# A fused state-space layer on one core: GpSimd's order of products, the first tick, the chunk changes and the feed-forward tiles are rearranged

**Profiler page.** How to read it: one execution, slowest core, us unless ns; L and a number is a source line. 1 busy time by engine, 2 the same in 40 slices (tenths; PEclk the granted TensorE clock), 3 DMA queues, 4 the chain that set the end, 5 groups by cost and what they waited for, 6 DMA issues and landing times.

```text
span 2630.5 us, 19717 instructions
## 1 busy us (share of the span) xinstructions
PE 2324.0 (88%) x5404; PEld 989.5 (38%) x5404; DVE 2102.1 (80%) x2547; ACT 1295.0 (49%) x2306; POOL 1999.6 (76%) x869
## 2 busy tenths in 40 slices
PE   7996999999997899999998899999995788888789
PEld 4542433343343333343333333333332333333334
DVE  4432888988896999999998789888998999999801
ACT  4641555555554555555555355545554544544300
POOL 0001888898887989999998888888888999999800
PEclk9997999999998999999999899999997899999989
DMA  4434232222235533333338323323325311211233
GB/s 148 151 141 157 92 101 96 94 75 94 87 101 182 212 117 117 110 107 109 117 111 294 109 96 109 115 94 109 104 88 206 103 54 63 73 59 60 80 132 116
DMA packets 137581, 301.32 MB, mean 115 GB/s; under 512 B 22208, under 2 KB 38848, under 8 KB 133376
## 3 DMA queue, kind: packets, MB, share of 16 engines
q1 hardware_dynamic: 137472, 300.07, 33.6%
HBM read 228.18 MB, written 71.70 MB: 114 GB/s over the span
## 4 chain that ended last, share of the span: by engine, by line
DVE 29%; PE 28%; POOL 21%; ACT 9%; issue 9%; DMA 2%; SPq 0%; DVEq 0%; ACTq 0%; POOLq 0%
POOL hb L1233 12%; DVE da L1081 11%; POOL hb L1221 9%; PE ps L520 8%; DVE ps L1110 7%; PE ps L603 6%; PE ps L621 6%; ACT da L844 5%; DVE hb L1081 5%; PE ps L588 4%; DVE hb L1098 3%; PE da L520 2%; DVE xc L1050 2%; ACT L856 1%; PE ps L487 1%
## 5 line engine op out<-in xcount | busy, mean ns | idle before, releaser
L1221 POOL TENSOR_TENSOR hb<-dtu,bb 128x1024 f32<-128x1024 f32 x512 | 1198.9, 2357 | 48.8 <-DVE dtu L1066 48.8
L844 ACT ACTIVATE da<-ndt,aex 128x512 f32<-128x512 f32 x1024 | 682.9, 686 | 959.4 <-DVE hb L1098 612.8
L1233 POOL TENSOR_TENSOR hb<-hb,cb 128x1024 f32<-128x1024 f32 x352 | 828.8, 2355 | 263.8 <-ACT states L851 201.7
L603 PE MATMUL ps<-hb,idt 128*128 128x512 f32 x1024 | 509.4, 632 | 147.1 <-POOL hb L1233 128.4
L1081 DVE TENSOR_TENSOR_SCAN hb<-da,hb 128x512 f32<-128x512 f32 x384 | 454.0, 1210 | 138.6 <-ACT da L844 75.0
L621 PE MATMUL ps<-yb,wo 128*128 128x512 f32 x1024 | 482.1, 626 | 74.9 <-DVE xo L1132 49.6
L1110 DVE TENSOR_TENSOR ps<-ps,hb 128x512 f32<-128x512 f32 x512 | 348.3, 680 | 76.0 <-PE ps L603 50.4
L1081 DVE TENSOR_TENSOR_SCAN hb<-da,states,hb 128x512 f32<-128x512 f32 x320 | 392.3, 1267 | 17.6 <-ACT da L844 16.0
L520 PE MATMUL ps<-xn,wx 128*128 128x512 f32 x768 | 349.9, 609 | 15.8 <-issue 15.8
L603 PEld LDWEIGHTS ps<-hb,idt 128*128 128x128 f32 x1024 | 193.4, 197 | 432.8 <-issue 206.2
L520 PE MATMUL ps<-xn,wg 128*128 128x512 f32 x768 | 345.0, 599 | 0.9 <-ACT fo L779 0.9
(11 more groups left out here) (125 smaller groups left out, 1730.3 us busy)
## 6 DMA issues: line engine op xcount, KB each, us to landing
wx<-w_in SPq DMA_DIRECT2D x64, 512.0 KB, 3.7
wo<-w_o SPq DMA_DIRECT2D x64, 512.0 KB, 3.4
wg<-w_g SPq DMA_DIRECT2D x48, 512.0 KB, 3.7
u_d<-uo SPq DMA_DIRECT2D x64, 256.0 KB, 2.0
ui<-u_d SPq DMA_DIRECT2D x64, 256.0 KB, 3.2
bb<-bc_d SPq DMA_DIRECT2D x16, 1024.0 KB, 8.9
cb<-bc_d SPq DMA_DIRECT2D x16, 1024.0 KB, 6.9
sgi<-sg_d SPq DMA_DIRECT2D x64, 256.0 KB, 2.8
```

Of the source, the lines that this page charges most:

```text
L603: ins = mm(p_y, idt[:], hb[:, q, n, :], start=(q == 0 and n == 0), stop=(q == PE_U[c] - 1 and n == U - 1))
L844: f(da[:, n, :], ndt[:, gs % 2, :], ACT.Exp, scale=aex[:, gs % 2, k:k + 1]).then_inc(act_da, 1)
L1221: nc.gpsimd.tensor_tensor(hb[:, q], w, bb[:, q * U:(q + 1) * U, :], ALU.mult).then_inc(pool_b, 1)
L1233: nc.gpsimd.tensor_tensor(hb[:, q], hb[:, q], cb[:, q * U:(q + 1) * U, :], ALU.mult).then_inc(pool_c, 1)
```

**Old kernel.**

| | before |
|---|---|
| median of 3 runs | 2631.84 us (2620.45 to 2641.07) |
| profiled execution | 2632.68 us, span 2630.5 us |
| busy: TensorE, VectorE, GpSimd, ScalarE | 2324.0, 2102.1, 1999.6, 1295.0 us |
| mean granted TensorE clock | 0.948 of full |
| GpSimd product, B or C (128 x 1024) | 2357, 2355 ns, x512 and x352 |
| VectorE scan (128 x 512) | 1210 to 1280 ns, x1024 |
| exponential on ScalarE (128 x 512) | 686 ns, x1024 |
| chain that ended last | DVE 29%, PE 28%, POOL 21%, ACT 9%, issue 9% |
| one slot late in chunk 0, between two scans of the same unit | 753.92 to 790.74 us, so 36.8 us |

**Reference program.**

```python
xn = layernorm(x)
proj = xn @ W_in.T;  x_, gate = split(proj)              # 2 x 2048 columns
x_ = silu(conv_b + sum_j conv_w[:, j] * shift(x_, j))    # 4 taps
ts, Bm, Cm = split(x_ @ W_x.T)                           # 64, 16, 16; each rms-normed
dt = softplus(ts @ W_dt.T + b_dt);  A = -exp(A_log)
# for each token, channel d and state n:
state = state * exp(dt * A[n]) + (dt * x_) * Bm[n]
y = sum_n state[n] * Cm[n]
s = ((y + x_ * D) * silu(gate)) @ W_out.T
# feed-forward with a router over pairs of tokens (8 experts, rank 32)
z = xn @ A_ffn;  mix = router_weights(xn[:, :8 cols of W], z) @ LiMEs
g = silu(xn @ W.T + b + (z * mix) @ Bmat * 0.5)
out = x + s * g
```

**Patch.** GpSimd now does the products with C of units 0 to 2 without a B product between them, then B products 5 to 7 alternate with products 3 to 5, and then the B products of the next slot's units 0 to 4 follow. The save of unit 0 moves into `finish`, ahead of the second table load and of the exponentials of unit 1. In tick 16 the projection comes first, the gates come before the router's last products, and the feed-forward tile moves to tick 17 with a bank and a staging tile of its own. In tick 31 the gate of chunk 1 comes ahead of that of chunk 0, and the tokens of the next chunk are loaded ahead of a weight tile. One of four quarters of the output projection moves to the other tick where a new chunk begins.

```diff
--- before.py
+++ after.py
@@ -27,6 +27,7 @@
 NU = N // U
 PB = 4
 WS = 3
+AHEAD = 5
 UPB = NU // PB
 WX = KH * P
 WXW = SS + K_CONV + 1
@@ -88,7 +89,7 @@
 
 def has_f(t):
 
-    return MT <= t < 2 * MT or 2 * MT <= t < XT and t % 2 == 0
+    return MT < t < 2 * MT or 2 * MT <= t < XT and t % 2 == 0
 
 
 def n_f(t):
@@ -185,6 +186,9 @@
             if t < 2 * LN:
                 return (xn0 if t < LN else xn1)[:, :, t % LN * P:(t % LN + 1) * P]
             return lnt[t % 2]
+
+        def p_f(t):
+            return p_s0 if t == MT else p_s1
 
         def p_x(t):
             return ps[6 * (t % 2)] if t < MT else ps[0]
@@ -210,7 +214,7 @@
         p_tr = [(ps[1], ps[2]), (ps[4], ps[5])]
         p_zh = ps[7][0:RANK + E, 0:P]
         p_sc = [ps[h][0:NA, 0:TT * E].rearrange("p (a b) -> p a b", a=TT) for h in (7, 4)]
-        p_mix = [ps[4], ps[7]]
+        p_mix = [ps[7], ps[1]]
 
 
         s_const, s_eps = sem("s_const"), sem("s_eps")
@@ -330,6 +334,8 @@
                     c, i = f_of(gx)
                     sp.wait_ge(act_f, n_f(gx))
                     sp.dma_start(g_d[c, i], fo[:]).then_inc(st_g, 16)
+                if gx == LAG:
+                    sp.dma_start(g_d[0, 0], xo[:]).then_inc(st_g, 16)
 
             def store_out(no):
                 sp.wait_ge(dve_o, no + 1)
@@ -381,16 +387,19 @@
                         sp.wait_ge(st_y, 16 * (gs - 1))
                     load_gate(gs)
 
+                if t == MT - 2:
+                    for s in range(WS):
+                        load_s(s)
+                if t == MT:
+                    load_u(0)
+                    load_u(1)
+
 
                 if t % MT == 0 and MT <= t <= XT:
                     sp.wait_ge(dve_ssn, t // MT)
                     sp.dma_start(bc_d[t // MT - 1].rearrange("a (n t) -> (a n) t", n=N),
                                  ssn_zp[R:SS, (t // MT - 1) % 2, :]).then_inc(st_bc, 16)
                 if t == MT:
-                    for s in range(WS):
-                        load_s(s)
-                    load_u(0)
-                    load_u(1)
                     sp.wait_ge(st_bc, 16)
                     for n in range(PB):
                         load_b(0, n)
@@ -424,6 +433,13 @@
                     sp.wait_ge(act_fc, n_f(t))
                     i = (f_of(t)[1] + 1) % OT
                     sp.dma_start(wf[:], w_f[i]).then_inc(ld_f, 16)
+                if t % MT == MT - 1 and MT < t < XT - 1:
+                    sp.wait_ge(pe_g, t - MT + 1)
+                    sp.wait_ge(pe_f, n_f(t if t < 2 * MT else t - 1))
+                    for h in range(2):
+                        sp.wait_ge(ln_st[h], 16 * TT // 4)
+                    sp.wait_ge(st_zp, 16 * (NC - 2))
+                    load_xn(t // MT + 1)
                 if MT <= t < XT and t + 2 < XT:
                     sp.wait_ge(pe_g, t - MT + 1)
                     if t < 2 * MT:
@@ -431,14 +447,6 @@
                     load_g(t + 2)
                 if t < MT:
                     x_stores(t)
-                if t % MT == MT - 1 and MT < t < XT - 1:
-                    sp.wait_ge(pe_g, t - MT + 1)
-                    sp.wait_ge(pe_f, n_f(t if t < 2 * MT else t - 1))
-                    for h in range(2):
-                        sp.wait_ge(ln_st[h], 16 * TT // 4)
-                    sp.wait_ge(st_zp, 16 * (NC - 2))
-                    load_xn(t // MT + 1)
-
 
                 if t == OLAG - 2:
                     load_o(0, 0)
@@ -496,11 +504,13 @@
                     ins = mm(p_sc[1][:, t, :], z_t[:, anchors], limett, start=True, stop=True)
                 ins.then_inc(r_pe, 1)
 
-            def mixes():
+            def turned_weights():
                 pe.wait_ge(r_dve, 4)
                 for t in range(TT):
                     ins = nc.tensor.transpose(p_mix[t // 8][0:E, (t % 8) * NA:(t % 8 + 1) * NA], rt(5)[:, t, :], idt[0:NA, 0:NA])
                 ins.then_inc(r_pe, 1)
+
+            def mixes():
                 pe.wait_ge(r_act, 3)
                 for h in range(2):
                     ins = mm(p_mix[h][0:RANK, :], limet, w_t[:, h * T:(h + 1) * T], start=True, stop=True)
@@ -562,6 +572,8 @@
                     pe.wait_ge(ld_g[t % 2], 16 * ((t - MT) // 2 + 1))
                     if has_f(t):
                         pe.wait_ge(act_fc, n_f(t))
+                    elif t == MT:
+                        pe.wait_ge(r_zp, 1)
                     else:
                         pe.wait_ge(act_sg, t - MT)
                 ins = project(p_s1, wg[:, t % 2, :], xn1, part)
@@ -570,7 +582,9 @@
 
             def gate0(t):
                 pe.wait_ge(ld_g[t % 2], 16 * ((t - MT) // 2 + 1))
-                if t > MT:
+                if t == LAG:
+                    pe.wait_ge(act_fc, 1)
+                elif t > MT:
                     pe.wait_ge(act_sg0, t - MT)
                 project(p_s0, wg[:, t % 2, :], xn0, 0)
                 project(p_s0, wg[:, t % 2, :], xn0, 1).then_inc(pe_g0, 1)
@@ -578,16 +592,18 @@
             def feed_forward(t, part):
                 c, i = f_of(t)
                 src = xn0 if c == 0 else xn1
+                bank = p_f(t)
                 if part == 0:
                     pe.wait_ge(ld_f, 16 * n_wf(t))
                     if t == MT:
                         pe.wait_ge(ld_zp, 16 * 2)
+                        pe.wait_ge(act_sg0, 1)
                     else:
                         pe.wait_ge(act_sg, t - MT)
                 for k in range(KH // 2 * part, KH // 2 * (part + 1)):
-                    mm(p_s1, wf[:, k * P:(k + 1) * P], src[:, k, :], start=(k == 0), stop=False)
+                    mm(bank, wf[:, k * P:(k + 1) * P], src[:, k, :], start=(k == 0), stop=False)
                 if part == 1:
-                    mm(p_s1, wf[SS:P, KH * P:KH * P + P], zp[c % 2], start=False, stop=True).then_inc(pe_f, 1)
+                    mm(bank, wf[SS:P, KH * P:KH * P + P], zp[c % 2], start=False, stop=True).then_inc(pe_f, 1)
 
             def sums(gs, q):
                 c = gs // MT
@@ -637,15 +653,14 @@
                     if t == TT - LN + 1:
                         scores()
                 elif t == MT:
+                    x_first(t)
+                    x_second(t)
                     rows_of(t - 1)
-                    x_first(t)
                     mean_squares(0)
-                    x_second(t)
                     z_of(0)
+                    turned_weights()
+                    gate0(t)
                     mixes()
-                    feed_forward(t, 0)
-                    feed_forward(t, 1)
-                    gate0(t)
                     gate_part(t, 0)
                     gate_part(t, 1)
                 elif t < XT:
@@ -658,6 +673,9 @@
                     if t % MT == 0:
                         mean_squares(t // MT - 1)
                     sums(gs, 0)
+                    if t == LAG:
+                        feed_forward(t - 1, 0)
+                        feed_forward(t - 1, 1)
                     if has_f(t):
                         feed_forward(t, 0)
                         if t % MT == 0:
@@ -671,16 +689,19 @@
                     sums(gs, 2)
                     if t % MT > 0:
                         rows_of(t - 1)
-                    if t < 2 * MT:
+                    if t < 2 * MT - 1:
                         gate0(t)
                     if has_f(t):
                         gate_part(t, 0)
                         gate_part(t, 1)
+                    if t == 2 * MT - 1:
+                        gate0(t)
                     if t >= OLAG and j == 0:
                         quarter(no, 0)
                         quarter(no, 1)
+                    if t >= OLAG and (j == 1) == (no % OT == 0):
                         quarter(no, 2)
-                    elif t >= OLAG:
+                    if t >= OLAG and j == 1:
                         quarter(no, 3)
                 elif t == XT:
                     rows_of(t - 1)
@@ -771,16 +792,19 @@
                     act.wait_ge(st_u[t % 2], 16 * (t // 2))
                 f(uo[:, t % 2, :], xc[:], ACT.Silu).then_inc(act_u, 1)
 
+            def f_to(t):
+                return xo[:] if t == MT else fo[:]
+
             def f_copy(t):
                 act.wait_ge(pe_f, n_f(t))
                 act.wait_ge(ld_f, 16 * n_wf(t))
-                if n_f(t) > 1:
+                if t > LAG:
                     act.wait_ge(st_g, 16 * (n_f(t) - 1))
-                f(fo[:], p_s1, ACT.Identity, bias=wf[:, FW - 1:FW]).then_inc(act_fc, 1)
+                f(f_to(t), p_f(t), ACT.Identity, bias=wf[:, FW - 1:FW]).then_inc(act_fc, 1)
 
             def f_out(t):
                 act.wait_ge(act_fc, n_f(t))
-                f(fo[:], fo[:], ACT.Silu).then_inc(act_f, 1)
+                f(f_to(t), f_to(t), ACT.Silu).then_inc(act_f, 1)
 
             def gate0_out(t):
                 act.wait_ge(pe_g0, t - MT + 1)
@@ -851,15 +875,18 @@
                 nc.scalar.copy(states[:, m, q * U:(q + 1) * U],
```

(37 more changed lines are left out.)

**Effect.** Run time went down by 3.1%.

| | before | after |
|---|---|---|
| median | 2629.8 us (2620.45 to 2641.07) | 2546.11 us (2545.16 to 2546.16) |
| ratio | | 0.9689, 95% interval 0.9662 to 0.9716 |
| profiled span | 2630.5 us | 2543.9 us |
| busy: TensorE, VectorE, GpSimd, ScalarE | 2324.0, 2102.1, 1999.6, 1295.0 us | 2301.1, 2098.4, 2003.9, 1296.1 us |
| mean granted TensorE clock | 0.948 | 0.96 |

The account below looks back on a forecast made before the run. No single engine was taken as the bound: TensorE, VectorE and GpSimd run in a ring, each near its limit. Terms 18 + 14 + 25 + 8 + 17 + 7 = 89 us, 82 taken for overlap: 2550 us, range 2512 to 2592.

Parts of the forecast that it names:

- GpSimd's order removes waits, so chunk 1 gains 1 us a slot, 14 in all.: Chunk 1: GpSimd's order removes VectorE's waits for units and lets products with C follow their scans; 14 us gained.
- The bound given for that chunk: Chunk 1: only waits can go, at most about 18 us per 300.
- The slower path that I had named: Units formed ahead delay the next slot's first product, about 1 us in each of 64 slots: 2672 us; slower: 0.02.
- Chunk 0: 36.8 to 35.5 us a slot, 18 us.: Chunk 0: slots fall from 36.8 to about 35.5 us, gaining 18 us over 15 slots.
- The chain was named as gate, state, product with C, sums: Chunks 0 and 2: moving unit 0's save earlier takes 1.28 and 1.30 us off this chain.
- Chunk 2: 1.7 us a slot, 25 us.: Chunk 2: has the most slack, so 1.7 us a slot is gained, 25 us in all.
- Chunk 3: 0.6 us a slot, 8 us.: Chunk 3: 0.6 us a slot is gained, 8 us in all.
- the bound of the forecast: Last chunk: GpSimd is busy 289.1 of 300 us, so at most about 11 us per 300 can go.
- First tick 17 us, first chunk change 7 us.: First tick: gates fill TensorE's 13.99 us wait for z, 17 us; first chunk change: earlier token load, 7 us.

**Why the prediction was right, and where it was wrong.**

**The total.** 2550 us was forecast and 2546.1 measured. That it came so close is luck: 89 us were summed up and the two traces differ by 86.6, but chunk 0's slots gave 18 us more than their term and chunk 1 24 us less (it lost time), with chunk 2 and the first chunk change 3 us less each, chunk 3 5 us more, the first tick and the end of the run 2 us more each. The term for chunk 1, where only GpSimd's order was to act, has the wrong sign.

**The main cause.** Two groups of edits share the 83.7 us about equally. Rearranging the ticks and chunk changes alone took the kernel from 2629.6 to 2589.0 us, 40.6 us, of which 18.8 lie ahead of the first finished slot. The other 42.9 us are what the early save and GpSimd's new order give together: in the traces 33.7 us in chunk 0, 11.3 in chunk 2 and 13.3 in chunk 3, less 17.3 in chunk 1. In chunk 0, the largest part, they shorten a ring of waits: save of unit 0 on ScalarE, products with C on GpSimd, VectorE's additions and last products, exponentials, two table loads, save. The save now stands ahead of the second table load (1.28 us) and of two exponentials (1.30 us). This early save alone took the old kernel from 2629.6 to 2576.3 us (ratio 0.98, 0.9781 to 0.9819), and on top of the rearranged ticks the kernel from 2589.0 to 2534.9, 54.1 us, which is more than the whole pair gives. GpSimd's new order shortens the same ring, as the third product with C comes two B products sooner: on top of the ticks alone it gives 36.7 us (2552.3). So with both in place each is worth little: the save put back late costs 6.2 us (2546.1 to 2552.3), and the order, put back to that of before, *wins* 11.2 us (2546.1 to 2534.9).

**"GpSimd's order removes waits, so chunk 1 gains 1 us a slot, 14 in all." This step failed.** Chunk 1 became 10.2 us slower, and with the old order put back it is 16.0 us faster than after the change (chunk 2: 17.0 us). The waits that the order removes in chunk 0 (VectorE for units, 30.2 us in 480 with neither the order nor the early save) do not exist in chunk 1. (The bound given for that chunk, 18 us per 300, is what TensorE left; VectorE, the busiest there, left 16.4.) There, GpSimd with three units formed ahead was ready *before* the first scans were and waited 1.93 us for them; the two further units filled more than that gap. In a feed-forward tick the first product with C now starts 1.1 us after VectorE's addition of x\*D, where it had started 0.55 us ahead of it. TensorE, with only that product left to wait for, stood 4.31 instead of 2.79 us. What I had not priced is the clock: after 4.3 us without work the granted clock was 0.53 of full for the next 3.6 us, so four sums took 3.68 us instead of 1.98. After gaps of 2.77 to 2.80 us in the kernel before it fell in some ticks and not in others (sums of 1.98 to 3.78 us). The Trainium skill (TensorE: Matmul & The Clock Gate, What's actually happening) says that the clock follows how busy the array has been of late, judged in windows that run on by themselves, so that a change's moment depends on where in a window the work falls; the spread behind equal gaps agrees with that. The slower path that I had named, about 1 us in each of 64 slots from units in front of the first product, was the right mechanism, with about that size (33 us over 32 slots of chunks 1 and 2), but absent from chunks 0 and 3. The forecast had it on its slow side instead of in the sum.

**"Chunk 0: 36.8 to 35.5 us a slot, 18 us."** That the save's place costs 1.28 and 1.30 us a slot was right, the size was half: the slot fell to 34.23 us, 36 us over 14 slots. The chain was named as gate, state, product with C, sums; the trace shows a ring through VectorE instead, with the gate ready 4.6 us before ScalarE takes it and TensorE's sums not on it. I took 1.3 us of the chain's 2.58, bounded by TensorE's busy share (379.7 of 400 us, so 34.96 us of work in a slot on average). But busy time includes what a wait itself makes slow (in three slots four sums took 3.47 to 3.68 us instead of 1.98 behind a wait of 2.34 us); without the wait TensorE is busy 400 of 400 us and the slot is 0.7 us shorter than that bound. The two edits are substitutes here: 36.83 us with neither, 34.92 with the save, 34.85 with the order, 34.23 with both.

**"Chunk 2: 1.7 us a slot, 25 us."** 21.8 us were measured, but for reasons partly not named. The early save gives 28.3 us there (589.8 to 561.5 us, both with the ticks rearranged), the new order takes 17.0 of it back, and of the 10.5 us of the rearranged ticks about 8 come from one slot at its start (46.1 to 38.0 us with the chunk-change edits alone): a quarter of the output projection was moved to the tick in which the stored y has arrived, so that a wait of 10.5 us goes. I had the quarter in the diff and left it out of the sum.

**"Chunk 3: 0.6 us a slot, 8 us."** 13.4 us were measured; they lie inside the bound of the forecast and come from the order alone (460.7 us with the old one). The wait that goes is GpSimd's own: with three units ahead it waited 1.1 us in each slot for the first scans and went on at 28.85 us a slot; with five ahead that wait is nearly gone (3.5 instead of 9.8 to 10.9 us in about ten slots), and the slots take 27.9 us on average. With the next slot's first product done after three of the five units the gain was gone again (461.3 us).

**"First tick 17 us, first chunk change 7 us."** 18.8 us up to the first finished slot, and 7.8 us in the slot across the chunk change with these edits alone (52.4 to 44.6 us). In the whole change that slot takes 48.1 us: it is 43.6 us with the old order, 45.0 with the late save and 44.9 with the rearranged ticks alone, so order and early save together cost about 3 us there.

**What stays open.** In the traces chunk 1 is 3.9 us shorter with the early save alone and 7.1 us with the rearranged ticks alone, though neither changes the work of its plain slots; fewer of its sums are slow behind the same gaps of 2.8 us. The phase of the gaps is a likely reason, but no run shifted the phase by itself, and such differences are no larger than the spread of one kernel's executions. Nor was it tried to give each chunk its own number of units ahead.

**What to carry to other kernels.**

Where an engine waits once per stage on a chain through a slow switch (a table load) and work that the chain doesn't need, move the small link in front of both: here the place of a copy of 0.19 us was worth 53 to 54 us, and 6 us where another edit had already shortened the same ring. "Form more ahead" pays only for an engine that waits for its consumer with nothing else to do; look stage by stage at who waits for whom, since the same order won 13 us in one chunk and lost 16 in another. When two edits attack the same wait, measure all four combinations: their gains (54 and 37 us) did not add (43).

**What the runs showed of the hardware.**

- A gap of 4.30 to 4.34 us on TensorE was followed by a granted clock near one half in each of the five such ticks of the kernel after (four sums of 128 x 512 in 3.67 to 3.68 us instead of 1.98); gaps of 2.77 to 2.80 us gave anything from 1.98 to 3.78 us in the kernel before.
- TensorE's busy time is no floor for a stage whose waits lower its clock: chunk 0's slot went from 36.83 us, of which 34.96 were busy on average, to 34.23 us, all of them busy.
- A gap of 2.34 us on TensorE was enough in some slots: in chunk 0 of the kernel before, three such gaps were followed by four sums in 3.47 to 3.68 us, the others by 1.98.
- A switch of ScalarE's table cost 1.29 to 1.30 us from the start of the load (1.28 us) to the start of the next activation.
